# Output projection of a transformer block: four single-precision products per tile in place of twelve products of split halves

### Which function is being tuned?

```python
def reference(x, ...):
    h = _L0_tok_ref(x, emb, W, b)                       # emb[x] @ W + b, times sqrt(512)
    h = h + _L0_attn_ref(_layernorm(h), W_qkv, b_qkv, W_out, b_out)
    h = h + _L0_ffn_ref(_layernorm(h), ...)             # shared expert, 7 routed experts, top 3
    return h

def _L0_attn_ref(x, W_qkv, b_qkv, W_out, b_out):
    ...                                                 # 16 heads of 32, rotary, causal softmax
    out = out.reshape(B, S, D)                          # the heads, [2048, 512] in all
    return out @ W_out.T + b_out                        # the output projection
```

### What was edited?

The projection multiplies the unsplit heads by the unsplit weights, both float32, in four products per tile. All splits of heads and of projection weights go, with their buffers and waits. Since the unsplit weights are now read until the last projection, the third load of the shared expert waits for that one, on SyncE's queue behind the store of `h` of the last tile, and its split moves from tile 12 to tile 15.

```diff
@@ phase_b: ScalarE and VectorE, last unit
-                    elif kind == "out_w":
-                        act.wait_ge(keep["out_w_in"], 16)
-                        act.activation(keep["out_wh"][what], keep["out_w"][:, what, :], ACT.Copy).then_inc(owh_ok, 1)
...
-                    elif kind == "out_w":
-                        dve.wait_ge(owh_ok, what + 1)
-                        dve.tensor_tensor(keep["out_wl"][what], keep["out_w"][:, what, :],
-                                          keep["out_wh"][what].bitcast(F32), ALU.subtract).then_inc(owl_ok, 1)
@@ phase_c
-        FIRST_SPLIT = 10
+        SPLIT_AT = (10, 11, TILES - 1)
...
-                weights.load(sp, 0)
+                weights.load(sp, 0, mats=range(MATS - 1))
...
                 def store_x(m, u):
+                    if m == TILES - 2:
+                        sp.wait_ge(proj, TILES)
+                        weights.load(sp, 0, mats=(MATS - 1,))
                     sp.wait_ge(xn_ok, m + 1)
...
                     parts = [(rt[:, 0, at], w2[:, 0, :]), (rt[:, 0, at], w2[:, 1, :]), (rt[:, 1, at], w2[:, 0, :])]
-                    parts += [(a[:, u, c * P:(c + 1) * P], w[c])
-                              for c in range(DC) for a, w in ((ah, wh), (ah, wl), (al, wh))]
-                    products(pe, ps_o[m % OB][:, :], parts,
-                             lambda i: pe.wait_ge(al_ok, m + 1) if i == 3 else None).then_inc(proj, 1)
+                    parts += [(heads[:, m, c * P:(c + 1) * P], wf[:, c, :]) for c in range(DC)]
+                    if m == 0:
+                        pe.wait_ge(keep["out_w_in"], 16)
+                    products(pe, ps_o[m % OB][:, :], parts).then_inc(proj, 1)
...
-                def high(m, u):
-                    if m >= 2:
-                        act.wait_ge(proj, m - 1)
-                    act.activation(ah[:, u, :], heads[:, m, :], ACT.Copy).then_inc(ah_ok, 1)
...
                 def split(m, u):
-                    if 0 <= m - FIRST_SPLIT < MATS:
-                        weights.split_high(act, 0, m - FIRST_SPLIT)
+                    if m in SPLIT_AT:
+                        weights.split_high(act, 0, SPLIT_AT.index(m))
 
-                steps((high, 3), (residual, 1), (out, 0), (split, 0))
+                steps((residual, 1), (out, 0), (split, 0))
...
-                def low(m, u):
-                    dve.wait_ge(ah_ok, m + 1)
-                    dve.tensor_tensor(al[:, u, :], heads[:, m, :], ah[:, u, :].bitcast(F32), ALU.subtract
-                                      ).then_inc(al_ok, 1)
...
-                steps((low, 3), (normalise, 0), (measure, 1), (logit, -1), (split, 0))
+                steps((normalise, 0), (measure, 1), (logit, -1), (split, 0))
```

More of the change, by code:

```diff
@@ L445, in phase_b @@
         norm = sem("norm")
-        owh_ok = sem("owh_ok")
-        owl_ok = sem("owl_ok")
         blocks = [(Q, kt) for Q in reversed(range(SEQ // QB)) for kt in range((Q + 1) * SPB)]
@@ L495, in beside @@
             if n + 1 == UNITS:
-                return sorted(out + [(0.0, ("out_load", n, 0))]
-                              + [(0.3 + 0.15 * c, ("out_w", n, c)) for c in range(DC)], key=lambda step: step[0])
+                return sorted(out + [(0.0, ("out_load", n, 0))], key=lambda step: step[0])
             for p, (start, split) in enumerate(((0.0, 0.1), (0.12, 0.22), (0.35, 0.45), (0.55, 0.65))):
@@ L579, in before @@
             return landing(n - 1, p + 2) if n > 0 else None
-        keep["out_wh"] = [q3t[:, 0, 0, c, :] for c in range(DC)]
-        keep["out_wl"] = [q3t[:, 0, 1, c, :] for c in range(DC)]
         with nc.Block() as block:
@@ L859, in _ @@
                 units(step)
-                dve.wait_ge(owl_ok, DC)
 MATS = 3
@@ L891, in stage, with load @@
         return self.rooms[:, bass.ds(at + m * DC * HID, DC * HID)]
-    def load(self, sp, l, expert=None):
+    def load(self, sp, l, expert=None, mats=range(MATS)):
         early = isinstance(l, int) and l < 4
-        for m in range(MATS):
+        for m in mats:
             if not early:
@@ L926, in phase_c @@
     heads, ident, rt, w2 = keep["q"], keep["ident"], keep["rt"], keep["w2"]
-    wh, wl = keep["out_wh"], keep["out_wl"]
+    wf = keep["out_w"]
     with ExitStack() as ctx:
@@ L935, in phase_c @@
         gb = sb("gb", [P, EXPERTS], F32)
-        ah = sb("ah", [P, 2, D], F32R)
-        al = sb("al", [P, 2, D], F32R)
         h = sb("h", [P, 2, D], F32)
@@ L948, in phase_c @@
         const_set = sem("const_set")
-        ah_ok = sem("ah_ok")
-        al_ok = sem("al_ok")
         proj = sem("proj")
@@ L1088, in split @@
                 def split(m, u):
-                    if 0 <= m - FIRST_SPLIT < MATS:
-                        weights.split_low(dve, 0, m - FIRST_SPLIT)
-                steps((low, 3), (normalise, 0), (measure, 1), (logit, -1), (split, 0))
+                    if m in SPLIT_AT:
+                        weights.split_low(dve, 0, SPLIT_AT.index(m))
+                steps((normalise, 0), (measure, 1), (logit, -1), (split, 0))
                 dve.wait_ge(gate_ok, TILES)
```

### What did one profiled run look like?

One profiled execution on the slowest core, in us unless ns is written; L12 is line 12 of the kernel. 1 busy time (PEld: TensorE's weight loads), 2 busy tenths in 40 slices (PEclk: granted clock), 3 DMA queues, 4 the chain that ended last, 5 costly groups with the idle time before them and its releaser, 6 DMA issues.

```text
span 1249.9 us, 19710 instructions
## 1 busy us (share of the span) xinstructions
PE 1178.3 (94%) x6136; PEld 835.9 (67%) x6136; DVE 593.8 (48%) x1301; ACT 540.3 (43%) x985; POOL 381.4 (31%) x378
## 2 busy tenths in 40 slices
PE   4798999999999999898899999999999999999995
PEld 3466444444454443687678888888888888888884
DVE  3326687877777874445383547222242223321221
ACT  3452676777767766234311336222242224222221
POOL 7230333333333422111037413222232323323221
PEclk9755899999999999899899999999999999999998
DMA  4020211212212120422125467623263332323332
GB/s 158 21 67 6 57 44 36 51 37 49 50 31 58 38 66 1 161 110 101 35 60 161 127 220 248 168 51 69 52 162 60 55 66 52 68 52 61 59 53 32
DMA packets 52103, 95.37 MB, mean 76 GB/s; under 512 B 10950, under 2 KB 11206, under 8 KB 51860
## 3 DMA queue, kind: packets, MB, share of 16 engines
q1 hardware_dynamic: 35540, 60.78, 15.5%
q0 software_dynamic: 14144, 28.99, 13.0%
q10 hardware_dynamic: 2304, 4.20, 1.3%
HBM read 49.62 MB, written 27.37 MB: 62 GB/s over the span
## 4 chain that ended last, share of the span: by engine, by line
PE 50%; DVE 1%; DMA 0%; ACT 0%; issue 0%; POOL 0%; ACTq 0%; POOLq 0%; DVEq 0%
PE e_ps_g L46 15%; PE e_ps_u L46 15%; PE e_ps_y L46 15%; PE e_ps_h L1548 2%; PE e_ps_x L1511 2%; DMA out<-shared,e_pairs 0%; POOL out L1472 0%; DVE e_hs L1653 0%; ACT L1207 0%; DVE r_eqt L1234 0%; DVE r_gts L1236 0%; DVE r_eq L1233 0%; DVE r_gt L1232 0%; DVE r_rank L1237 0%; DVE e_xl L1625 0%
## 5 line engine op out<-in xcount | busy, mean ns | idle before, releaser
L1472 POOL DMA_INDIRECT out<-shared,e_pairs x54 | 86.7, 1606 | 336.8 <-ACT shared L1569 308.7
L46 PE MATMUL e_ps_g<-W,e_xh 128*128 (+1 forms) x560 | 180.9, 404 | 2.3 <-DVE e_xl L1625 2.3
L46 PE MATMUL e_ps_y<-W,e_hh 128*128 (+1 forms) x560 | 178.2, 399 | 1.8 <-DVE e_hl L1661 1.8
L46 PE MATMUL e_ps_u<-W,e_xh 128*128 (+1 forms) x560 | 172.5, 389 | 0.0
L723 PEld LDWEIGHTS b_sc_t<-W 97*128 97x128 f32 x384 | 69.0, 191 | 137.7 <-ACT b_e L795 80.7
L1653 DVE TENSOR_TENSOR e_hs<-e_ps_u,e_sg 128x512 f32<-128x512 f32 x70 | 48.4, 691 | 230.4 <-PE e_ps_u L46 230.3
L723 PE MATMUL b_sc_t<-W 97*128 97x512 f32 (+3 forms) x384 | 146.3, 411 | 7.8 <-ACT b_e L795 4.4
L795 ACT ACTIVATE b_e<-b_sc_t 128x512 f32<-128x512 f32 (+3 forms) x256 | 119.6, 486 | 71.9 <-PE b_sc_t L723 69.2
L836 DVE CUSTOM_DVE_ANT_0 b_ring<-b_ring,mask_q 128x128 f32<-128x128 f32 (+3 forms) x256 | 119.0, 516 | 33.1 <-PE b_ring L703 32.0
L703 PE MATMUL b_ring<-W 96*128 96x512 f32 (+3 forms) x384 | 120.0, 375 | 0.5 <-issue 0.2
L46 PEld LDWEIGHTS e_ps_u<-W,e_xh 128*128 128x128 f32 x560 | 105.0, 188 | 22.1 <-issue 0.3
(11 more groups left out here) (205 smaller groups left out, 1867.6 us busy)
## 6 DMA issues: line engine op xcount, KB each, us to landing
shared<-in_w SPq DMA_DIRECT2D x14, 1024.0 KB, 7.7
W<-W SPq DMA_DIRECT2D x128, 64.0 KB, 2.0
W<-b_lo SPq DMA_DIRECT2D x128, 64.0 KB, 2.0
shared<-in_wg SPq DMA_DIRECT2D x7, 1024.0 KB, 8.5
out<-c_h SPq DMA_DIRECT2D x16, 256.0 KB, 2.1
xn<-c_xn SPq DMA_DIRECT2D x16, 256.0 KB, 2.0
shared<-out ACTq DMA_DIRECT2D x16, 256.0 KB, 3.2
out<-shared SPq DMA_DIRECT2D x16, 256.0 KB, 3.7
```

Source lines behind the costliest of these rows:

```text
L46: last = pe.matmul(out, l, r, start=(i == 0), stop=(i == len(terms) - 1))
L1472: pool.indirect_dma_start(out=t["out"], out_offset=bass.IndirectOffsetOnAxis(ap=pairs[:, a.at, 0:1], axis=0), in_=y[:, a.u, :], in_offset= ...
```

### How long did it take before?

| what | before |
|---|---|
| time, median of 3 runs (lowest to highest) | 1253.03 us (1251.49 to 1254.28) |
| the profiled execution: its own time / its span | 1251.78 us / 1249.9 us |
| mean granted clock of TensorE | 0.951 |
| TensorE busy, whole span | 1178.3 us (94%) |
| TensorE busy from 520 to 540 us and from 540 to 560 us | 20.00 and 20.00 us of 20 |
| VectorE / ScalarE busy from 540 to 560 us | 9.01 / 7.17 us of 20 |
| first / last product of the output projection starts | 506.9 / 585.4 us |
| a 1 MB load of the shared expert, three issued together, issue to landing | 8.0 us |

### Did it help?

Slower: a run takes 0.67% more time than it did.

The changed kernel took 1261.39 us (median of 4 runs, 1260.54 to 1261.71), the kernel before 1252.74 us (1251.49 to 1254.28): a ratio of 1.0067, 95% interval 1.005 to 1.0085. It is slower by 8.65 us.

The account below looks back on a forecast made before the run. TensorE was taken to bound the changed stage. Longer products +11 us, first tile +0.7, end of stage +2, and queue stall and first wait about -2 made about +12 us: 1265 us, range 1260 to 1270.

Parts of the forecast that it names:

- TensorE bounds the stage and the removed splits buy almost nothing: Projection stage: TensorE busy 20.00 of 20 us mid-stage, VectorE and ScalarE under half, so dropping splits gains almost nothing.
- a plain product of 512 columns is two passes of about 0.44 us: Projection on TensorE: four plain products are eight passes, 3.5 us against 2.81 us per tile; +11 us over 16 tiles.
- 0.7 us for the first tile at half clock: Start of the projection stage: the first tile runs at half clock, adding about +0.7 us.
- the end of the stage +2 us: After the last projection: late third load and chained splits end about 12.5 us after it, against 10.9 before; +2 us.
- the split that leaves tile 12 and to the first wait for a split head: Engine queues: tile 12's split no longer stalls and the first split-head wait goes, together about -2 us.
- The other side, about 1240 us: Projection rival: plain passes pace at 0.234 us, eight replace twelve, saving 15 us; about 1240 with later tail; faster 0.05.

### Why was the prediction right, and where its terms were off?

The main cause is the length of the products on the engine that bounds the stage. Four plain products per tile take 3.44 us of TensorE, the twelve split-half ones took 2.81 us: 0.63 us a tile, 10.1 us over 16 tiles. With the stalls taken out of both forms (the shared expert's splits cut to 64 columns, its third matrix loaded early), the plain products cost 9.7 us. In the measured change part of that was covered by smaller stalls of TensorE behind the splits of the shared expert's weights, the late load came on top, and the first product started 0.6 us sooner: 10.1 - 2.8 + 2.7 - 0.6 = 9.4 us, the difference of the profiled spans (1249.9 to 1259.3); the medians differ by 8.65 us.

- **The prediction said that TensorE bounds the stage and the removed splits buy almost nothing.** Right for the pace: with head splits left out for 14 of 16 tiles, the period stayed at 4.78 us. They bought something else: that kernel was 2.5 us faster. Its stalls ahead of the transposes were 0.97 and 0.97 us, against 1.57, 0.57 and 0.99 us before, and most of the gain in its profile is at the end of the stage (9.45 us against 11.61), where the third stall is gone.
- **It said that a plain product of 512 columns is two passes of about 0.44 us, so 0.7 us more per tile and +11 us.** Right in kind; one pass, that is one record, took 0.43 us: 0.63 us a tile, +10.1 us. The working does not give the 0.44. It took the difference of two record lengths, 618 and 391 ns, as the difference in pace; 0.227 us on top of 0.234 us is 0.46 us, which would have been about +14 us. The paces differ by 0.196 us, less than the lengths do. That 0.44 stood so close to the measured pace was luck.
- **It added 0.7 us for the first tile at half clock.** That did not show. From the stage's first product to the first gate product of tile 0 there are four projections, and the kernel took 2.5 us more (19.90 against 17.39), which is 4 x 0.63. The half clock did not grow with the first tile: it held for 6.2 us from the first product before (506.88 to 513.06) and for 5.9 us after (506.29 to 512.14).
- **It gave the end of the stage +2 us.** From the last projection to the experts, measured +2.7 (11.61 to 14.27). The mis-sized piece is the load: about 5 us were assumed from issue to use, 6.5 us passed (595.35 to 601.82). With the load put back at the start the kernel took 1258.81 us, +5.2 us over the one before, and the end 10.98 us. The end without the late load is not one number, though: in the five profiles with the third matrix early it took 9.45 to 11.61 us.
- **It credited about 2 us to the split that leaves tile 12 and to the first wait for a split head.** This is the step that failed as an explanation. With the plain products and the third split back at tile 12, the stretch from the first gate product of tile 0 to that of tile 12, twelve tiles, took 66.18 us, exactly as without it. The stall of that split (0.99 us before) lies behind the last projection, in the end of the stage, which the sum had counted already. The first wait cost TensorE nothing: the first projection product came 1.42 us after the stage's first product before (506.88 to 508.30) and 1.41 us after it in the changed kernel (506.29 to 507.70).
- **The credit that came, 2.8 us (3.9 us of stall and half clock before, 1.1 after), lies at the remaining two splits.** Leaving out head splits alone did not bring it: with twelve split products that stretch still took 61.26 us, against 61.37. With the head splits gone, the stalls shrank as the products grew: 1.34 and 1.20 us with three plain products and a period of 4.55 us, 0.97 and 0.97 us with twelve split ones and 4.78 us, 0.48 and 0.34 us with four plain ones and 5.42 us, and only in the last did the clock stay full up to the last projection. What longer products would do with the head splits still in the queues was not run.
- **The other side, about 1240 us, needed a plain pass at the pace of a split-half product, 0.234 us.** The trace refuted it: 0.43 us.

The earlier start of the stage (506.88 to 506.29 us) is no gain of the change. The four profiles with the projection weights split in attention start it at 505.83 to 506.88 us, the four without at 506.29 to 508.37 us.

The sum came out near the measured time, 1265 against 1261.39 us, because its main mechanism held and its pace of 0.44 us, by luck, came close. It was 3.6 us high: of its terms, two costs were set too large and the credit too small, which the undersized end did not make up; the rest is rounding, the earlier start, and medians that differ by less than the two profiled spans.

What stays open: how much the half clock behind a stall varies from run to run. The profiled execution of the twelve products with the late load was the slowest of its ten (1256.23 us of 1253.96 to 1256.23) and had 6.8 us of half clock ahead of the last projection. The late load's price, in runs, was 1.4 us with split products and 3.4 us with plain ones; that spread was not taken apart.

### What carries over to other kernels?

Count matrix work in the records that the trace shows and in their pace, not in products: here four plain single-precision products (eight records of 0.43 us) replaced twelve split-half ones of 0.234 us and were longer. Work taken off engines that do not bound the stage paid only where they held up the bounding one: behind 2 us splits in the same queues. When a buffer's life is lengthened, look for the load that must now wait for it, and count that load's whole chain (issue, landing, splits) behind the last reader.

### What did the runs show of the hardware?

- A split-half product of 512 columns paced at 0.234 us at full clock, a plain record of the same columns at 0.43 us: 1.84 times as long. The weight loads ahead of each took about 0.19 us in both forms, and TensorE was busy throughout.
- Idle stretches could cost more than their length, and not each time. After a stall of 1.57 us in the kernel before, TensorE's granted clock was 0.62 and 0.52 in the next 4 us; in the kernel with three products it was still 1.00 after a stall of 1.34 us, and 0.51 and 0.64 after a second one of 1.20 us, six microseconds later. With twelve split products and the late load it stayed at 1.00 for 5 us after a first stall of 1.57 us; with a second one of 1.57 us, 6.5 us later, it fell to 0.50. After stalls of 0.48 and 0.34 us in the changed kernel it stayed at 1.00. At 0.50, that is 1.2 GHz, a transposition group took 1.09 to 1.12 us instead of 0.64.
